# A second attention walked by quads of heads, with column sums of a split operand, and a residual epilogue inside the steps

## The chip, the core and the metric

The kernel runs on one core of a Trainium2 chip. The metric is device time in microseconds (us) for one execution, from launch to end. Below, PE is the matrix engine (PEld its weight loads), DVE the vector engine, ACT the scalar engine, POOL is GpSimd, SP the engine that only issues transfers. Each engine works through its own instruction stream in order; between engines there are semaphores.

## What is computed

Two transformer layers on 8 x 256 tokens of width 256. Layer 0 is a causal attention with 16 heads of 16 and a gated feed-forward with a Hadamard transform. Layer 1 is the part that matters here: a second attention with 16 heads of 128, and a mixture of 32 experts of which each token takes 8. The second attention's output is unusual: the probabilities are summed over the queries, and each value vector is scaled by the sum of its own key.

```python
# _L1_attn_ref
qkv = jnp.einsum('bsh,hf->bsf', x, w_qkv)      # 3 x 16 heads x 128
scores = jnp.einsum('bhqd,bhkd->bhqk', q, k) / jnp.sqrt(jnp.float32(D_HEAD))
probs = jax.nn.softmax(scores, axis=-1)
values = jnp.einsum('bhqk,bhkd->bhkd', probs, v)   # column sum of probs, times v
out = jnp.einsum('bsf,fh->bsh', values, w_o)
```

The last lines join the two branches of layer 1: silu(expert output) x attention output + the residual.

## The kernel before

The program has four blocks: layer 0 (to about 450 us in the profile), normalisation and routing (to 555), the routed experts (to 826), and the second attention with the epilogue (`attention1`, to the end). The blocks are separated by barriers. The change lies in `attention1`, with small parts in the blocks before it.

`attention1` does 64 steps of one head and one group g of 512 tokens (two sequences): head by head, four groups in each. The engines' order is written out by hand; eight steps form the body of a hardware loop (`drive`, lines 1359 to 1366). Every fp32 operand of a matmul is split into a rounded part ("hi") and a rest ("lo"), and three matmuls make one product (`split3`, lines 691 to 693).

In a step PE makes Q and K of the step (psQ, psK), the out projection of the step before (psO), its column sums (psC), the scores (psS, two sequences), and V (psV). ACT makes the hi parts (L1512, L1506), the exponentials with row sums (L1518) and the first half of the scaled probabilities (L1523). DVE makes the lo parts (L1541, L1543, L1558), the row maxima (L1594) and the second half of the probabilities (L1553). The column sums are eight passes over a column of ones with the probabilities as weights (L1462); the projected, unscaled values come out of psO, and DVE multiplies them by the sums, token by token, and adds them to `s1`, four instructions of 128x256 in each step (L1569).

Beside that POOL gathers the experts' rows, two of 128 KB in each step (L1414, into four buffers), and DVE mixes them with the router's weights (L1585). POOL also splits the next head's weights, 128x1024, hi and lo (L1394, L1396), once in a head, behind the gathers of the third group. SP loads the heads' raw weights, two buffers, as the splits free them, and issues the reload of the residual (2 MB). The silu, the product and the residual add form an epilogue behind the last step (`tail`, L1532, L1603, L1607, and L1444 on POOL).

Of the kernel before, what the change touches and what calls it, by code (L numbers as in the profile page):

```python
# [5 lines left out]
P = 128  # L6
ALU = mybir.AluOpType
ACT = mybir.ActivationFunctionType
AX = mybir.AxisListType
# [31 lines left out]
def layer0(nc, ctx, t, x2, x2_dram, w):  # L41
# [56 lines left out]
    stats_ok, aggr_ok, veps_ok, rstd_ok, xn_ok = (sem(n) for n in ("stats_ok", "aggr_ok", "veps_ok", "rstd_ok", "xn_ok"))  # L98
# [13 lines left out]
    x2_stored = t["x2_stored"]  # L112
# [327 lines left out]
    def _(dve):  # L440
        def x_stats(a):
            for i in range(2):
                m = dve.bn_stats(stats[:, i], of_batch(x2, a)[:, D * i:D * (i + 1)])
            m.then_inc(stats_ok, 1)
            dve.wait_ge(stats_ok, a.n + 1)
# [3 lines left out]
            m.then_inc(aggr_ok, 1)  # L449
            dve.wait_ge(aggr_ok, a.n + 1)  # L450
            dve.tensor_scalar(veps[:], mv[:, :, 1], EPS, None, ALU.add).then_inc(veps_ok, 1)
# [248 lines left out]
def normalise_and_route(nc, ctx, t, x2, xhi, xlo, routed, args):  # L700
# [22 lines left out]
    score = sb("score", [P, NT, NE])  # L723
# [8 lines left out]
    above = sb("above", [P, NT, 8, 8])  # L732
    equal = sb("equal", [P, NT, 8, 8])
# [13 lines left out]
    work = sb("shared_work", [P, 3, 512])  # L747
# [265 lines left out]
    def _(dve):  # L1013
# [10 lines left out]
        dve.wait_ge(t["x2_stored"], 16 * 8)  # L1024
# [101 lines left out]

class Tile:
# [14 lines left out]
def routed_experts(nc, ctx, t, routed):  # L1142
# [7 lines left out]
    w, ids, owner = routed["w"], routed["ids"], routed["owner"]  # L1150
    xg = sb("xg", [P, RING, 256])
# [136 lines left out]

POOL_SUMS = 4


class Step:


    def __init__(self, i, k):
        self.i, self.k = i, k
        self.n = 8 * i + k
        self.g = k % 4
        self.par = (k // 4) % 2
        self.head = 2 * i + k // 4  # L1300

    def back(self, j):
        return Step(self.i, self.k - j)


def attention1(nc, ctx, t, xhi, xlo, s1, f, x2, x2_dram, routed, args, out):
# [5 lines left out]
    NH, NP = 16, 8  # L1312
# [5 lines left out]
    def sem(name):  # L1318
        return ctx.enter_context(nc.semaphore(name))

    raw = sb("raw_head", [P, 2, 1024])
    whi = sb("head_hi", [P, 2, 1024], F32R)
    wlo = sb("head_lo", [P, 2, 1024], F32R)
    ohi = [sb("q1_hi", [P, 512], F32R), sb("k1_hi", [P, 512], F32R)]
    olo = [sb("q1_lo", [P, 512], F32R), sb("k1_lo", [P, 512], F32R)]
# [4 lines left out]
    first = sb("probs_first", [P, 2, 256])  # L1330
    probs = sb("probs", [P, 2, 256])
    one = sb("one", [P, 1])
    csum = sb("csum", [P, 4])
    vhi = sb("val_hi", [P, 512], F32R)
    vlo = sb("val_lo", [P, 512], F32R)
    ps = lambda n: ctx.enter_context(nc.psum_tensor(n, [P, 512], F32))
    psQK, psV, psS, psC, psO = [ps("psQ1"), ps("psK1")], ps("psV1"), [ps("psS10"), ps("psS11")], ps("psC1"), [ps("psO0"), ps("psO1")]

    zeros = sb("zeros", [P, 1024])
    gidx = sb("gidx", [P, 2, 8], I32)  # L1340
    gw = sb("gw", [P, 2, 8])
    yg = sb("yg", [P, 4, 256])
    mix = sb("mix", [P, 2, 256])
    gidx_ok, gw_ok, mixed, f_ok = (sem("a1_" + n) for n in ("gidx_ok", "gw_ok", "mixed", "f_ok"))
    wait_done = t["wait_done"]
    gathered = [sem(f"a1_gathered{i}") for i in range(4)]
    raw_in = [sem("head_in0"), sem("head_in1")]
    x2_in = sem("x2_in")
    silf_ok, prod_ok, sum_ok, out_stored = sem("silf_ok"), sem("prod_ok"), sem("sum_ok"), sem("out_stored")
    two = lambda z, k: z[:, 2 * k:2 * k + 2].rearrange("p t d -> p (t d)")  # L1350
    whi_ok, wlo_ok, v_ok, scores_ok, max_ok, exp_ok, rden_ok, first_ok, probs_ok, c_ok, csum_ok, vhi_ok, vlo_ok, o_ok, acc_ok, zeroed = (
        sem("a1_" + n) for n in ("whi_ok", "wlo_ok", "v_ok", "scores_ok", "max_ok", "exp_ok", "rden_ok", "first_ok", "probs_ok",
                                 "c_ok", "csum_ok", "vhi_ok", "vlo_ok", "o_ok", "acc_ok", "zeroed"))
    p_ok = [sem("a1_q_ok"), sem("a1_k_ok")]
    phi_ok = [sem("a1_qhi_ok"), sem("a1_khi_ok")]
    plo_ok = [sem("a1_qlo_ok"), sem("a1_klo_ok")]
    block = ctx.enter_context(nc.Block())

    def drive(eng, step, tail):

        for k in range(8):
            step(Step(0, k))
        with eng.Fori(1, NH // 2) as i:
            for k in range(8):
                step(Step(i, k))
        tail(Step(NH // 2, 0))

    exists = lambda n: not isinstance(n, int) or n >= 0

    @block.sync  # L1370
    def _(sp):
        def load(head_i, par, uses):
            wait(sp, wlo_ok, 2 * (uses - 2) + par + 1)
            src = args["heads"][2 * head_i + par]
            sp.dma_start(raw[:, par], src).then_inc(raw_in[par], 16)
        for par in range(2):
            load(0, par, 1)
        sp.dma_start(x2[:], x2_dram.rearrange("(i p) d -> p i d", p=P)).then_inc(x2_in, 16)
        with sp.Fori(1, NH // 2) as i:
            for par in range(2):  # L1380
                load(i, par, i + 1)
        for k in range(NP):
            sp.wait_ge(sum_ok, k + 1)
            sp.dma_start(out.rearrange("(i p) d -> p i d", p=P)[:, 2 * k:2 * k + 2], f[:, 2 * k:2 * k + 2]).then_inc(out_stored, 16)
        sp.wait_ge(out_stored, 16 * NP)

    @block.gpsimd
    def _(pool):
        def split(i, par):
            if isinstance(i, int) and i == 0 and par == 1:  # L1390
                pool.wait_ge(wlo_ok, 1)
            pool.wait_ge(raw_in[par], 16 * (i + 1))
            wait(pool, o_ok, 8 * i + 4 * par - 4)
            pool.tensor_tensor(whi[:, par], raw[:, par], zeros[:, 0:raw.shape[2]], ALU.add).then_inc(whi_ok, 1)  # L1394
            pool.wait_ge(whi_ok, 2 * i + par + 1)
            pool.tensor_tensor(wlo[:, par], raw[:, par], whi[:, par].bitcast(F32), ALU.subtract).then_inc(wlo_ok, 1)  # L1396

        def of_tile(buf, s):
            return buf[:, s.head] if isinstance(s.head, int) else buf[:, bass.ds(s.head, 1)].rearrange("p o k -> p (o k)")

        def gather(s):

            if s.g == 0:
                wait(pool, mixed, 8 * s.head - 8)
                pool.sem_inc(wait_done, 1)
                pool.tensor_copy(gidx[:, s.par], of_tile(routed["slots"], s)).then_inc(gidx_ok, 1)
                pool.tensor_copy(gw[:, s.par], of_tile(routed["weights"], s)).then_inc(gw_ok, 1)
                pool.wait_ge(gidx_ok, s.head + 1)
                pool.sem_inc(wait_done, 1)
            for j in range(2):  # L1410
                q = (2 * s.k + j) % 4
                wait(pool, mixed, 2 * s.n + j - 3)
                pool.sem_inc(wait_done, 1)
                pool.indirect_dma_start(yg[:, q], None, routed["y_dram"],  # L1414
                                        bass.IndirectOffsetOnAxis(ap=gidx[:, s.par, 2 * s.g + j:2 * s.g + j + 1], axis=0)).then_inc(gathered[q], 16)

        def add_tile(s):
            pool.wait_ge(mixed, 8 * s.head + 8)
            dst = of_tile(f, s)
            pool.tensor_tensor(dst, mix[:, s.par], dst, ALU.add).then_inc(f_ok, 1)  # L1420

        def step(s, last=False):
            gather(s)
            if s.g == 2 and exists(s.n - 4):
                add_tile(s.back(4))
            if s.g == 2 and not last:
                nxt = Step(s.i, s.k + 4)
                split(nxt.i if nxt.k < 8 else nxt.i + 1, nxt.par)

        pool.memset(one[:], 1.0).then_inc(zeroed, 1)  # L1430
        pool.memset(zeros[:], 0.0).then_inc(zeroed, 1)
        pool.wait_ge(zeroed, 2)
        for k in range(8):
            step(Step(0, k))
        with pool.Fori(1, NH // 2 - 1) as i:
            for k in range(8):
                step(Step(i, k))
        for k in range(8):
            step(Step(NH // 2 - 1, k), last=k >= 4)
        add_tile(Step(NH // 2, -4))  # L1440
        pool.wait_ge(x2_in, 16)
        for k in range(POOL_SUMS):
            pool.wait_ge(prod_ok, k + 1)
# [288 lines left out]
```

## Time and profile before

| | |
|---|---|
| median of 3 runs | 1408.08 us (1405.96 to 1412.36) |
| the profiled execution | 1412.6 us, span 1410.8 us |
| mean granted clock of PE | 0.942 of full speed |
| busy over the span | PE 89%, PEld 81%, DVE 73%, ACT 49%, POOL 35% |
| second attention, 835 to 1390 us | PE 530.6 us, DVE 463.7, ACT 282.5, POOL 205.7, clock 0.95 |

The span is from the first to the last instruction; the execution's own time has 1.8 us more around it. A busy share says how long an engine had an instruction in work, not that it set the pace; a granted clock of 1.0 is 2.4 GHz, of 0.5 it is 1.2 GHz. In the rows further down, a line's number is that of the code above, `<-` joins what is written to what is read, and what stands in brackets at the end of a timeline's row is the engine's idle time in front of the instruction and what ended it.

### The profile page before, as it was taken

The page shows a single profiled execution, that of the slowest core. Times are in us where ns is not written, and L with a number is a line of the kernel's source. Part 1 is how long each engine was busy: PE and PEld are TensorE (multiplying, and loading weights), DVE is VectorE, ACT ScalarE, POOL GpSimd, SP SyncE. Part 2 cuts the span into 40 slices and gives each one's busy share as a digit, 9 for nine tenths or more (in the row PEclk, how much of TensorE's full clock was granted, in tenths as well). Part 3 has the DMA queues.
Part 4 walks back from the last instruction along what each step waited for, and adds up shares of the span by engine and source line. Part 5 has one row for each costly group of instructions (what it writes and reads, how often), then busy time and mean ns, then how long its engine had stood idle before and what let it go on. Part 6 is the DMA issues. An engine that isn't in the chain of part 4 may idle for free. (4 is left out here: it accounts for less than half of the span.)

```text
span 1410.8 us, 28967 instructions
## 1 busy us (share of the span) xinstructions
PE 1250.9 (89%) x8690; PEld 1147.7 (81%) x8691; DVE 1027.8 (73%) x2375; ACT 688.0 (49%) x2083; POOL 491.9 (35%) x486
## 2 busy tenths in 40 slices
PE   1599999999996678899999969999999999999995
PEld 0599999999996456799999858888888888888884
DVE  5366666666664697866666658888888888888888
ACT  2265656565563346344444435555555555455544
POOL 6111111111111323566666513333343334333432
PEclk8699999999998788999999989999999999999998
DMA  5220221122111900455555851111111111111102
GB/s 184 75 70 22 69 84 50 33 81 82 35 55 51 404 17 20 134 170 170 170 167 171 141 168 45 46 46 45 45 45 45 45 45 48 41 45 46 35 26 71
DMA packets 82475, 117.88 MB, mean 84 GB/s; under 512 B 12272, under 2 KB 66160, under 8 KB 82416
## 3 DMA queue, kind: packets, MB, share of 16 engines
q1 hardware_dynamic: 66528, 77.33, 16.4%
q0 software_dynamic: 13824, 37.77, 10.7%
q10 hardware_dynamic: 2064, 2.10, 0.4%
q8 instruction: 25, 0.41, 0.1%
q14 instruction: 34, 0.28, 0.1%
HBM read 81.50 MB, written 35.65 MB: 83 GB/s over the span
## 5 line engine op out<-in xcount | busy, mean ns | idle before, releaser
L1414 POOL DMA_INDIRECT yg<-y_scratch,gidx x128 | 122.4, 956 | 343.6 <-DVE mix L1585 321.0
L1518 ACT ACTIVATE e<-psS,negmax 128x256 f32<-128x256 f32 x256 | 118.0, 473 | 240.8 <-DVE negmax L1594 240.8
L1189 POOL DMA_INDIRECT xg<-xn_scratch,ids x160 | 154.3, 964 | 105.4 <-PE psXr L1202 89.6
L1211 PE MATMUL psGr<-xT,wgu 128*128 128x128 f32 x1280 | 172.0, 278 | 8.5 <-ACT xT L1231 7.2
L1211 PEld LDWEIGHTS psGr<-xT,wgu 128*128 128x128 f32 x1280 | 157.5, 194 | 11.0 <-ACT xT L1231 8.6
L582 POOL TENSOR_TENSOR hlo<-hid,hhi 128x256 fp32r<-128x256 f32 x64 | 47.2, 737 | 339.3 <-ACT hhi L393 339.3
L376 ACT ACTIVATE e<-psS,negmax 128x128 f32<-128x128 f32 x128 | 47.0, 368 | 161.0 <-DVE negmax L487 156.9
L1594 DVE TENSOR_REDUCE negmax<-psS 128x2 f32<-128x512 f32 x128 | 88.5, 691 | 48.6 <-PE psS L693 47.0
L1553 DVE SCALAR_TENSOR_TENSOR probs<-e,rden,probs_first 128x256 f32<-128x256 f32 x128 | 93.5, 771 | 21.0 <-ACT probs_first L1523 20.1
L1569 DVE SCALAR_TENSOR_TENSOR s<-psO,csum,s 128x256 f32<-128x256 f32 x256 | 106.2, 477 | 2.3
L1220 PE MATMUL psDr<-expert_w,hid_r 128*128 x320 | 96.5, 383 | 0.4 <-DVE hid_r L1265 0.4
L1231 ACT ACTIVATE xT<-psXr 128x256 f32<-128x256 f32 x160 | 61.3, 383 | 67.9 <-PE psXr L1202 67.7
L1236 ACT ACTIVATE sil_r<-psGr 128x128 f32<-128x128 f32 x160 | 44.3, 277 | 95.2 <-PE psGr L1211 95.2
L1260 DVE COPY wgu<-expert_w 128x512 f32 x160 | 68.9, 431 | 28.9 <-issue 20.1
L691 PE MATMUL psS<-k_hi,q_hi 128*128 128x256 f32 x256 | 83.7, 327 | 3.2 <-DVE k_lo L1543 2.8
L1462 PEld LDWEIGHTS psC<-one,probs 128*128 128x128 f32 x512 | 64.0, 196 | 24.2 <-DVE probs L1553 24.2
L1265 DVE TENSOR_TENSOR hid_r<-psGr,sil_r 128x128 f32<-128x128 f32 x160 | 46.4, 290 | 50.7 <-ACT sil_r L1236 46.8
L1462 PE MATMUL psC<-one,probs 128*128 128x1 f32 x512 | 64.0, 246 | 21.2 <-DVE probs L1553 21.2
L693 PE MATMUL psS<-k_hi,q_lo 128*128 128x256 f32 x256 | 78.0, 305 | 0.0
L692 PE MATMUL psS<-k_lo,q_hi 128*128 128x256 f32 x256 | 77.7, 304 | 0.0
L486 DVE TENSOR_REDUCE negmax<-psS 128x1 f32<-128x128 f32 x128 | 36.6, 286 | 54.7 <-PE psS L251 54.3
L691 PE MATMUL psC<-eThi,vhi 128*128 128x256 f32 (+1 forms) x256 | 74.8, 292 | 1.0 <-DVE eTlo L491 0.9
(278 smaller groups left out, 4342.1 us busy)
## 6 DMA issues: line engine op xcount, KB each, us to landing
y_scratch<-y SPq DMA_DIRECT2D x160, 128.0 KB, 1.7
expert_w<-in_experts SPq DMA_DIRECT2D x4, 3072.0 KB, 24.9
raw_head<-in_heads SPq DMA_DIRECT2D x16, 512.0 KB, 3.3
q_stack<-qk_scratch SPq DMA_DIRECT2D x96, 64.0 KB, 2.5
k_stack<-qk_scratch SPq DMA_DIRECT2D x96, 64.0 KB, 2.3
qk_scratch<-qch SPq DMA_DIRECT2D x8, 512.0 KB, 3.0
qk_scratch<-kch SPq DMA_DIRECT2D x8, 512.0 KB, 3.2
xg<-xn_scratch,ids POOLq DMA_INDIRECT x160, 3.0
```

Of the source, the lines that this page charges most:

```text
L691: mm(out, a_hi, b_hi, start=start, stop=False, skip_group_check=skip)
L692: mm(out, a_hi, b_lo, start=False, stop=False, skip_group_check=skip)
L693: return mm(out, a_lo, b_hi, start=False, stop=stop, skip_group_check=skip)
L1189: pool.indirect_dma_start(xg[:, n % RING], None, routed["xn_dram"], bass.IndirectOffsetOnAxis(ap=ids[:, n:n + 1], axis=0)).then_inc(gather ...
L1211: m = pe.matmul(psG[b.k % 2][:, P * j:P * (j + 1)], wgu[:, b.k % 2, 256 * c + P * j:256 * c + P * (j + 1)], xT[:, b.k % 2, c * P:(c + 1) * ...
L1220: pe.matmul(psD[b.k % 2][:, 0:256], hid[:, b.k % 2], w[:, bass.ds(owner_of(pe, regs, b), 1), 512:768].rearrange("p o n -> p (o n)"), start ...
L1414: pool.indirect_dma_start(yg[:, q], None, routed["y_dram"], bass.IndirectOffsetOnAxis(ap=gidx[:, s.par, 2 * s.g + j:2 * s.g + j + 1], axis ...
L1462: last = mm(psC[:, c:c + 1], probs[:, c // 2, P * (c % 2):P * (c % 2 + 1)], one[:], start=True, stop=True)
L1518: m = act.activation(e[:, c], psS[b][:, 256 * i:256 * i + 256], ACT.Exp, bias=negmax[:, c:c + 1], accum_out=den[:, c:c + 1])
L1553: m = dve.scalar_tensor_tensor(probs[:, b], e[:, 2 * b + 1], rden[:, 2 * b + 1:2 * b + 2], first[:, b], ALU.mult, ALU.add)
L1569: m = dve.scalar_tensor_tensor(dst, psO[i // 2][:, 256 * (i % 2):256 * (i % 2) + 256], csum[:, i:i + 1], dst, ALU.mult, ALU.add)
L1594: dve.tensor_reduce(negmax[:, 2 * b:2 * b + 2], psS[b][:].rearrange("p (i k) -> p i k", i=2), AX.X, ALU.max, negate=True).then_inc(max_ok, 1)
```

## The change

`attention1` is rewritten. What is new in it:

- The 64 steps go by quads of heads: for each quad, for each of the four groups, its four heads (`Step`). All steps are written out, without hardware loops. The weights of eight heads have buffers (`slot`), so a quad's weights stay while the four groups pass.
- The out projection of four heads adds up in psO; DVE moves it to `s1` once in four steps, with two instructions of 128x512 (`accumulate`).
- The values are scaled ahead of the projection: the probabilities are split into hi (ACT) and lo (POOL), two matmuls with a 128x128 matrix of ones as weights give the sums of the columns, the same in every partition; ACT copies them to SBUF, DVE multiplies V by them (`scale_values`), ACT and POOL split the product (`vals_hi`, `vals_lo`, two buffers).
- The lag of the stages grows: a step's column sums and V come two steps later on PE, its out projection three steps later.
- Heads 0 to 3 are split by ACT (hi) and DVE (lo) at the beginning, heads 4 to 15 by ACT (hi) and POOL (lo) at `split_step`. The raw weights have four buffers; the first four heads are loaded at the start of the expert block, ahead of its stores on SP. For this the routing block's scratch tiles and the raw weights share one buffer.
- The gathers have seven buffers and are spread over 58 steps (`gathers_by`); they are added straight to the expert output tile, so the copies of indices and weights and the tile adds on POOL go.
- The silu becomes a tanh and a product (`gate`), and gates, products and residual adds stand inside steps 51 to 67 for each group of tiles.

Outside, in layer 0 two semaphores become one, with counts doubled. The core of the diff:

```diff
@@ class Step
+    def __init__(self, n):
+        self.n = n
+        self.quad, self.g = n // 16, n % 16 // 4
+        self.head = 4 * self.quad + n % 4
+        self.slot = self.head % 8
+        self.turn = 4 * self.quad + self.g
+        self.opens, self.closes = n % 4 == 0, n % 4 == 3
+def gathers_by(n):
+    return 0 if n < 0 else min(128, -(-128 * (n + 1) // MIXED_BY))     # MIXED_BY = 58
+def split_step(head):
+    return 16 * (head // 4 - 1) + 4 + 3 * (head % 4)
@@ routed_experts, sync
+        for q in range(4):
+            sp.dma_start(raw[:, q], heads[q]).then_inc(routed["raw_in"][q % 2], 16)
         drive(sp, step, 0)
@@ attention1, gpsimd
+        def weights_lo(head):
+            pool.wait_ge(whi_ok, head + 1)
+            pool.tensor_tensor(wlo[:, head % 8], raw[:, head % 4], whi[:, head % 8].bitcast(F32), ALU.subtract).then_inc(wlo_ok, 1)
+        def probs_lo(s):
+            pool.wait_ge(phi_ok, s.n + 1)
+            pool.tensor_tensor(plo[:], probs[:], phi[:].bitcast(F32), ALU.subtract).then_inc(plo_ok, 1)
+        def values_lo(s):
+            pool.wait_ge(vshi_ok, s.n + 1)
+            pool.tensor_tensor(vslo[:, s.n % 2], vs[:], vshi[:, s.n % 2].bitcast(F32), ALU.subtract).then_inc(vslo_ok, 1)
...
+        for n in range(STEPS + 3):
+            if real(n - 2):
+                probs_lo(real(n - 2))
+            if real(n - 3):
+                values_lo(real(n - 3))
+            for m in range(gathers_by(n - 1), gathers_by(n)):
+                gather(m)
+            for head in range(4, NH):
+                if split_step(head) == n:
+                    weights_lo(head)
...
@@ attention1, tensor
+        def column_sums(s):
+            wait(pe, csum_ok, s.n)
+            pe.wait_ge(plo_ok, s.n + 1)
+            mm(psC[:], ones[:], phi[:], start=True, stop=False)
+            mm(psC[:], ones[:], plo[:], start=False, stop=True).then_inc(c_ok, 1)
...
+        for n in range(STEPS + 3):
+            if real(n):
+                queries(real(n))
+                keys(real(n))
+            if real(n - 2):
+                column_sums(real(n - 2))
+                values(real(n - 2))
+            if real(n - 3):
+                out_proj(real(n - 3))
+            if real(n):
+                scores(real(n))
@@ attention1, scalar
+        for n in range(STEPS + 3):
+            if real(n - 1):
+                exps(real(n - 1))
+            if 1 <= n + 1 < 4:
+                weights_hi(n + 1)
+            if real(n):
+                queries_hi(real(n))
+                keys_hi(real(n))
+            if real(n - 2):
+                copy_sums(real(n - 2))
+            if real(n - 1):
+                first_probs(real(n - 1))
+            if real(n - 2):
+                values_hi(real(n - 2))
+            if real(n - 1):
+                probs_hi(real(n - 1))
+            for head in range(4, NH):
+                if split_step(head) == n:
+                    weights_hi(head)
+            if n in gate_step:
+                gate_tanh(gate_step.index(n))
@@ attention1, vector
+        for n in range(STEPS + 4):
+            if real(n - 1):
+                row_max(real(n - 1))
+            if real(n - 4) and real(n - 4).closes:
+                accumulate(real(n - 4))
+            if 1 <= n + 1 < 4:
+                first_weights_lo(n + 1)
+            for m in range(gathers_by(n - 2), gathers_by(n - 1)):
+                mix_in(m)
+            if real(n - 1):
+                reciprocals(real(n - 1))
+            if real(n):
+                queries_lo(real(n))
+                keys_lo(real(n))
+            if real(n - 2):
+                scale_values(real(n - 2))
+            if real(n - 1):
+                add_probs(real(n - 1))
...
```

## Rows read from the trace of the kernel before

**Rows 1.** Waits of PE, 835 to 1395: us in total, times, longest.

```profile
PE psC L1462 <- DVE probs L1553: 21.2, 15, 1.5
```

**Rows 2.** Busy us (instructions) of PE, PEld, DVE, ACT, POOL; clock, DMA share, GB/s.

```profile
837.92:1386.98 549.06, 525.28 (x3139) 472.26 (x3140) 460.73 (x938) 281.21 (x820) 205.71 (x199) 0.95 0.14 43
926.20:931.80 5.60, 5.60 (x20) 5.01 (x20) 3.91 (x10) 2.15 (x9) 2.24 (x4) 0.50 0.36 123
```

**Rows 3.** Timeline of PE over one step: start, us, instruction.

```profile
1109.73 0.28 PE L691 MATMUL psO<-head_hi,val_hi 128*128 128x256 f32 x1
...
1111.17 0.95 PE L1462 MATMUL psC<-one,probs 128*128 128x1 f32 x8
1111.97 0.36 PE L691 MATMUL psS<-k_hi,q_hi 128*128 128x256 f32 x1
...
1113.49 0.40 PE L691 MATMUL psV<-x_hi,head_hi 128*128 128x512 f32 x1
...
1114.88 0.39 PE L691 MATMUL psQ<-x_hi,head_hi 128*128 128x512 f32 x1
...
1117.61 0.28 PE L691 MATMUL psO<-head_hi,val_hi 128*128 128x256 f32 x1
```

**Rows 4.** Timeline of DVE and POOL, single instructions of the second attention.

```profile
914.98 0.68 DVE L1543 TENSOR_TENSOR k_lo<-psK,k_hi 128x512 fp32r<-128x512 f32 x1
...
921.45 3.39 DVE L1553 SCALAR_TENSOR_TENSOR probs<-e,rden,probs_first 128x256 f32<-128x256 f32 x2 [0.36 <-ACT probs_first L1523]
922.12 2.44 POOL L1396 TENSOR_TENSOR head_lo<-raw_head,head_hi 128x1024 fp32r<-128x1024 f32 x1
...
925.37 0.67 DVE L1543 TENSOR_TENSOR k_lo<-psK,k_hi 128x512 fp32r<-128x512 f32 x1
...
935.48 0.69 DVE L1543 TENSOR_TENSOR k_lo<-psK,k_hi 128x512 fp32r<-128x512 f32 x1 [0.61 <-ACT k_hi L1512]
...
1031.76 0.67 DVE L1543 TENSOR_TENSOR k_lo<-psK,k_hi 128x512 fp32r<-128x512 f32 x1
...
1039.20 0.68 DVE L1543 TENSOR_TENSOR k_lo<-psK,k_hi 128x512 fp32r<-128x512 f32 x1
...
1094.35 0.95 POOL L1414 DMA_INDIRECT yg<-y_scratch,gidx  x1 [0.30 <-issue]
...
1108.66 0.88 DVE L1553 SCALAR_TENSOR_TENSOR probs<-e,rden,probs_first 128x256 f32<-128x256 f32 x2
```

**Rows 5.** Timeline of ACT in the last step.

```profile
1389.95 0.47 ACT L1518 ACTIVATE e<-psS,negmax 128x256 f32<-128x256 f32 x1 [3.17 <-DVE negmax L1594]
...
1391.76 0.61 ACT L1506 ACTIVATE val_hi<-psV 128x512 fp32r<-128x512 f32 x1
...
1392.52 0.91 ACT L1523 ACTIVATE probs_first<-e,rden 128x256 f32<-128x256 f32 x2
```

**Rows 6.** Groups of instructions by line, 835 to 1395: busy us, mean ns, idle before.

```profile
L1585 DVE SCALAR_TENSOR_TENSOR mix<-yg,gw,mix 128x256 f32<-128x256 f32 x112 | 53.7, 480 | 7.2 <-DVE mix L1585 1.8
```

**Rows 7.** One line's instructions: ns shortest/median/longest, first and last start.

```profile
L1444 POOL TENSOR_TENSOR x<-x,x_again x4: 1257/1645/1709, 1396.8 to 1401.7; 128x512 f32<-128x512 f32 x4
```

**Rows 8.** Chain of waits where the second attention begins: start, us, what.

```profile
826.27 3.34 DMA raw_head<-in_heads
...
829.63 1.06 ACT head_hi L1527
...
830.72 1.24 DVE head_lo L1622
```

**Rows 9.** Issues of transfers, 555 to 570 and 826 to 840: median us to landing.

```profile
xg<-xn_scratch,ids POOLq DMA_INDIRECT x11, 3.0
...
yg<-y_scratch,gidx POOLq DMA_INDIRECT x4, 6.5
```

**Rows 10.** Timeline of DVE at the end.

```profile
1389.22 1.41 DVE L1594 TENSOR_REDUCE negmax<-psS 128x2 f32<-128x512 f32 x2 [0.58 <-PE psS L693]
...
1407.54 0.69 DVE L1607 TENSOR_TENSOR x<-x,x_again 128x512 f32<-128x512 f32 x1
```

More of the change, by code:

```diff
@@ L1341, in attention1 @@
[L1341 to L1356, printed above, removed]
@@ L1357, in attention1 @@
-    block = ctx.enter_context(nc.Block())
[L1359 to L1368, printed above, removed]
+    first = sb("probs_first", [P, 512])
+    probs = sb("probs", [P, 512])
+    phi = sb("probs_hi", [P, 512], F32R)
+    plo = sb("probs_lo", [P, 512], F32R)
+    ones = sb("ones_r", [P, P], F32R)
@@ L1370, in _, with real @@
+    mixed, tanh_ok, gf_ok, prod_ok, pool_sum, dve_sum = (sem(n) for n in ("mixed", "tanh_ok", "gf_ok", "prod_ok", "pool_sum", "dve_sum"))
+    x2_dma, out_stored = t["x2_dma"], sem("out_stored")
+    tiles = lambda z, g, h: z[:, 4 * g + 2 * h:4 * g + 2 * h + 2].rearrange("p t d -> p (t d)")
+    gate_step = (51, 55, 59, 61)
+    block = ctx.enter_context(nc.Block())
+    def real(n):
+        return Step(n) if 0 <= n < STEPS else None
     @block.sync
     def _(sp):
[L1372 to L1385, printed above, removed]
+        def load(head):
+            if head < 8:
+                sp.wait_ge(wlo_first, head - 3)
+            else:
+                sp.wait_ge(wlo_ok, head - 7)
+            sp.wait_ge(raw_in[head % 2], 16 * (head // 2))
+            sp.dma_start(raw[:, head % 4], args["heads"][head]).then_inc(raw_in[head % 2], 16)
@@ new lines, in store @@
+        def store(g, h):
+            dst = out.rearrange("(i p) d -> p i d", p=P)[:, 4 * g + 2 * h:4 * g + 2 * h + 2]
+            sp.dma_start(dst, f[:, 4 * g + 2 * h:4 * g + 2 * h + 2]).then_inc(out_stored, 16)
+        for head in range(4, 8):
+            load(head)
+        sp.dma_start(x2[:], x2_dram.rearrange("(i p) d -> p i d", p=P)).then_inc(x2_dma, 16)
+        for head in range(8, NH):
+            load(head)
+        for g in range(3):
+            for h in range(2):
+                sp.wait_ge(pool_sum, 2 * g + h + 1)
+                store(g, h)
@@ L1387, in _ @@
+        for h in range(2):
+            sp.wait_ge(dve_sum, h + 1)
+            store(3, h)
+        sp.wait_ge(out_stored, 16 * 8)
     @block.gpsimd
     def _(pool):
[L1389 to L1443, printed above, removed]
-            pool.tensor_tensor(two(f, k), two(f, k), two(x2, k), ALU.add).then_inc(sum_ok, 1)
+        def weights_lo(head):
+            pool.wait_ge(whi_ok, head + 1)
+            pool.tensor_tensor(wlo[:, head % 8], raw[:, head % 4], whi[:, head % 8].bitcast(F32), ALU.subtract).then_inc(wlo_ok, 1)
@@ new lines, in residual @@
+        def residual(g, h):
+            pool.wait_ge(prod_ok, 2 * g + h + 1)
+            pool.tensor_tensor(tiles(f, g, h), tiles(f, g, h), tiles(x2, g, h), ALU.add).then_inc(pool_sum, 1)
+        pool.memset(ones[:].bitcast(F32), 1.0)
+        for n in range(STEPS + 3):
[8 more added lines that the diff above has]
+                    weights_lo(head)
+            if n == 54:
+                pool.wait_ge(x2_dma, 16 * 9)
+            for g in range(3):
+                if n == 56 + 4 * g:
+                    residual(g, 0)
+                if n == 57 + 4 * g:
+                    residual(g, 1)
@@ L1508, in step, with weights_hi @@
[L1508 to L1512 removed]
+        def weights_hi(head):
+            act.wait_ge(raw_in[head % 2], 16 * (head // 2 + 1))
+            if head >= 8:
+                act.wait_ge(o_ok, 16 * (head // 4 - 2) + 13 + head % 4)
+            act.activation(whi[:, head % 8], raw[:, head % 4], ACT.Copy).then_inc(whi_ok, 1)
@@ L1534, in _, with values_hi, probs_hi, gate_tanh @@
-        drive(act, step, tail)
+        def values_hi(s):
+            act.wait_ge(vs_ok, s.n + 1)
+            wait(act, o_ok, s.n - 1)
+            act.activation(vshi[:, s.n % 2], vs[:], ACT.Copy).then_inc(vshi_ok, 1)
+        def probs_hi(s):
+            act.wait_ge(probs_ok, s.n + 1)
+            wait(act, c_ok, s.n)
+            act.activation(phi[:], probs[:], ACT.Copy).then_inc(phi_ok, 1)
+        def gate_tanh(g):
+            act.wait_ge(mixed, 32 * g + 32)
+            wait(act, gf_ok, 2 * g)
+            for h in range(2):
+                act.activation(th[:, h], tiles(f, g, h), ACT.Tanh, scale=0.5).then_inc(tanh_ok, 1)
@@ L1545, in reciprocals, with mix_in @@
+        def mix_in(m):
+            tile, k = source_of(m)
+            dve.wait_ge(gathered[m % RECENT], 16 * (m // RECENT + 1))
+            wait(dve, mixed, m - 1)
+            dve.scalar_tensor_tensor(f[:, tile], yg[:, m % RECENT], routed["weights"][:, tile, k:k + 1], f[:, tile], ALU.mult, ALU.add).then_inc(mixed, 1)
         def reciprocals(s):
@@ L1626, in build @@
+        dve.wait_ge(x2_dma, 16 * 9)
+        for h in range(2):
+            dve.wait_ge(prod_ok, 6 + h + 1)
+            dve.tensor_tensor(tiles(f, 3, h), tiles(f, 3, h), tiles(x2, 3, h), ALU.add).then_inc(dve_sum, 1)
 def build(nc, args, out):
```

301 lines of the change are left out of this document (143 added, 158 removed).

## The prediction

> **What bounds the kernel now.** I read the profiled execution: 1412.6 us with a span of 1410.8; the runs shown have a median of 1408.1, so my sum is made on 1412.6 and the difference taken off the median. First the waits of PE in the second attention: only one is long, the column sums waiting for the probabilities, 21.2 us in 15 waits [rows 1]. Then the busy time by stage: from the first to the last k_lo the stage lasts 549.06 us, PE is busy 525.3 of them at a mean granted clock of 0.95 [rows 2]. Those are 63 steps, so 8.72 each. Then one undisturbed step on PE's timeline: out projection at 1109.73, the next one at 1117.61, so 7.88 with PE never idle: out projection 1.44, column sums 0.80, scores 1.52, V 1.39, Q and K together 2.73 [rows 3]. So 63 x 7.88 = 496.4 us are PE's own work, and 52.6 us are lost, in the 15 places where a weight split falls.
>
> What happens there is seen on three timelines. GpSimd's weight split (head_lo, 128x1024) begins at 922.12 and takes 2.44. VectorE's two probability instructions, which also read two SBUF operands, begin at 921.45 and take 3.39 in all instead of the 0.88 of an undisturbed pair [rows 4]. PE waits for them; then it runs at the half level: from 926.20 to 931.80 the granted clock is 0.50, 1.2 in place of 2.4 GHz [rows 2]. 52.6 / 15 = 3.5 us per event, of which 1.4 is idle (21.2 / 15) and 2.1 the slow clock behind it.
>
> **The steps of PE afterwards.** Q, K, V, scores and out projection keep their count and shape. The eight 128x1 passes of the column sums (0.80) go; two 512-wide matmuls with a constant matrix come. The twelve 512-wide ones of Q and K take 2.73, 0.228 each, so 0.46. A step is 7.88 - 0.80 + 0.46 = 7.54, and 63 x 7.54 = 475.0 where today it is 549.06. If nothing stalls, **-74.0 us**.
>
> **What could stall it, engine by engine.** Durations: ACT's four exponentials run from 1389.95 to 1391.76 (1.81), a 512-wide copy 0.61, the first probabilities 0.91 [rows 5]. VectorE: 1.41 for the two row maxima, 0.68 per 512-wide split, 0.48 per mix, 0.88 per probability pair [rows 4, 6, 10]. GpSimd: a 512-wide two-operand instruction 1.26 undisturbed, a gather 0.95 + 0.30 of issue, a 1024-wide split 2.44 [rows 4, 7]. Per step that makes ACT 1.81 + 0.91 + 5 x 0.61 = 5.8, VectorE 1.41 + 3 x 0.68 + 2.2 x 0.48 + 0.88 + 0.2 + a quarter of 1.4 = 5.9, GpSimd 2 x 1.26 + 2.2 x 1.25 = 5.3 (128 gathers in 58 steps are 2.2 a step). None reaches 7.54. The four scalings of the old accumulation leave VectorE; two 512-wide adds every fourth step replace them.
>
> Next the order. Let 0 be the start of the column sums of head-step n-2 on PE (program step n). Sums end at 0.45, V at 1.85; ScalarE copies the sums until 1.3, makes the first probabilities of n-1 until 2.2; VectorE scales the values 2.05 to 2.75, adds the probabilities until 3.6; ScalarE splits the values until 3.4 and the probabilities until 4.2; GpSimd's probs_lo of n-1 runs 4.3 to 5.55. PE wants it for the next column sums at 7.54: 2.0 us of slack. In the same way k_lo of the next step is ready at 9.0 to 10 while the scores want it at 10.8, and vals_lo is ready at 6.8 while the out projection wants it at 9.4. All waits look back at least one step, with **one exception**.
>
> The exception is the weight split of heads 4 to 15. Both halves are put at the same program step: ScalarE's head_hi at the very end of it, behind the split of the probabilities, and GpSimd's head_lo also at its end. But GpSimd runs its step n with data of step n-1, so it is there at about 1.5, after its gathers, and stands at the wait until ScalarE has done head_hi, 4.2 + 1.06 [rows 8] = 5.3. Then head_lo takes 2.44, to 7.8. Behind it in GpSimd's queue stands probs_lo of n-1, which could have begun at 4.3: it runs 7.85 to 9.1, and PE's column sums, wanted at 7.54, start at 9.2. **PE idles 1.7 us in each of 12 steps.** VectorE's mix, which waits since 5.5 for the same operands' path as at 922, may slip in between head_lo and probs_lo (0.4), which makes 2.1. I take 1.9.
>
> By the Trainium skill, SBUF — State Buffer, "Who interferes with whom", a VectorE instruction with two SBUF inputs and a GpSimd one that reads SBUF exclude each other, whole instructions at a time. The probability pair of rows 4 agrees with that (2.5 us longer beside a 2.44 us split). By that rule the mix goes between and the idle is 2.1 each time, 12 x 0.2 = 2.4 us more than my sum; without any exclusion it is 1.7, 2.4 us less.
>
> What idle of that size costs is in the rows of before: 1.4 idle was followed by 2.1 of slow clock on average, but unevenly: the k_lo of 925.37 comes 10.39 behind the one before it and 10.11 ahead of the next, the one of 1031.76 only 7.44 ahead of the next [rows 4]. So 12 x (1.9 + 2.1) = **+48 us**; ends: 12 x 1.7 = 20 where the clock holds, 12 x (2.1 + 3.2) = 64 where each event is like that of 925.37 (10.39 + 10.11 - 2 x 7.88 = 4.74, less 1.5 idle, is 3.2).
>
> **The remaining terms.** Entry of the second attention: today PE waits for the first head's load (3.34), ScalarE's split (1.06) and VectorE's (1.24), until 831.96 [rows 8]. The loads now lie in the expert stage, so the load goes: **-3.4**. The clearing of the sums (under that load today) goes too, for nothing. The first three steps have no V or out projection to cover the chain k_hi, k_lo, and carry the splits of heads 1 to 3 (1.06 + 1.24 each) in front of it on ScalarE and VectorE; today's first steps are also long; I take **+5**, 0 to 10.
>
> Expert stage: 2 MB of head weights are issued on SP as the first gathers start. A gather there lands in 3.0; at 826 to 840, beside 2 MB of reload and the head loads, they took 6.5 [rows 9]. The first expert tile waits for it: **+3.5**, 0 to 7 (7 if the first stored tiles, which queue on SP behind the loads, are late as well).
>
> End: today from the last row maxima (1389.22 and 0.7 later, so the scores end at about 1390.0) to the end are 20.8, with eight combines behind the last step [rows 10]. Then: maxima and exponentials 2.0, rest of the last probabilities to 5.1 (they wait for step 62's sums), probs_lo 6.5, sums and copy 7.5, V and scaling 9, split 11.1, out projection 12.7, accumulation 14.2, two products 15.6, two adds 16.9, and 2.6 for the store as today (from the end of the last add, 1408.23, to 1410.8 [rows 10]): 19.5, plus 2 for a PE at half clock: **+1**, -2 to +4. The tanh gates, products and residual adds, now inside steps 51 to 65: two-operand instructions that delay maxima by 0.8 or GpSimd by 0.5 under slacks of about 1 and 2: **+1.5**, 0 to 6. The merged counters and shared buffers change no instruction's size: 0.
>
> **Sum:** -74.0 + 48 - 3.4 + 5 + 3.5 + 1 + 1.5 = -18.4 us. Span 1392.4, own time 1394.2, on the median 1408.1 - 18.4 = **1390 us**. With the ends of the unknown terms it lies between 1356 and 1414, mostly 1368 to 1406.
>
> **Rivals.**
> *A. The stall is small.* If PE's clock holds at these 12 idles, or head_hi comes earlier than ScalarE's order gives, the term is 20 or less: 1362; with no stall at all 1342. For: the 7.44 behind 1031.76; PE works without pause before each idle, and now has 12, not 15, in 64 steps. Against: the whole chain probs_hi, head_hi, head_lo, probs_lo is fixed by program order, 3.5 us longer than without the split against 2.0 of slack.
> *B. Ordinary steps stall too, and it is slower.* Twelve of the 58 gathering steps have three gathers (128 - 2 x 58 = 12). GpSimd's work is then 6.3 us; if the gathers come late enough that the mix, and with it q_lo and k_lo, miss the scores by 1.4, each costs the 3.5 of today's events: 12 x 3.5 = 42, 1432. From six such steps on (18.4 / 3.5 = 5.3) nothing is gained. For: the mix stands in front of reciprocals, q_lo and k_lo on VectorE; k_lo has about 1 us of slack. Against: gathers land some 3 us after issue [rows 9] and are used about 5 us after it.
> *C. A little in every step.* The two new GpSimd instructions (2.5 us a step) hold the mixes back; if k_lo is then late by 0.3 in each of 50 steps, +15: 1405, no change. Against: that slack again; a stall of 0.3 has no clock behind it in the rows.
>
> **Chances.** Forecast 0.56, A 0.17, B 0.15, C 0.12. The range should leave out A's end with no stall and most of B: 1355 to 1413. Of the forecast's own range about nine tenths lie more than 0.5% (7 us, about what can be told apart here) below 1408, the rest within it; C is mostly within; B slower. Faster 0.70, same 0.14, slower 0.16.
>
> **What would show it.** PE's waits: no column-sum wait on VectorE's probabilities any more, instead 12 waits on GpSimd's probs_lo of 1.6 to 2.2, at program steps 5, 8, 11, 14 and so on, each one step behind a head_lo, with half clock behind most of them; step lengths of 7.5 elsewhere; GpSimd idle for about 4 us in front of each head_lo, released by ScalarE's head_hi. First Q about 2.4 us after the stage begins. It is wrong if steps without a split are longer than 7.8, if PE waits for k_lo or vals_lo, or if the 12 waits are missing.

## The result, and the profile after

The changed kernel takes 1354.0 us (median of four runs, 1353.2 to 1354.8), the kernel before in the same comparison 1409.1 us (1406.0 to 1412.4): a ratio of 0.961, 95% interval 0.959 to 0.963. It is faster, by 55 us, three times the 18 that I forecast, and 1354.0 lies one microsecond below the low end of the range. The profiled execution has an own time of 1353.7 us against 1412.6.

The page's line of busy time and shares, of the changed kernel:

```profile
PE 1197.6 (89%) x8306; PEld 1089.0 (81%) x8307; DVE 973.4 (72%) x2095; ACT 773.3 (57%) x2225; POOL 607.6 (45%) x549
```

PE's share is 89% as before: work and idle shrank together. ScalarE and GpSimd have more to do (57% after 49%, 45% after 35%), and both are still far from full; where GpSimd holds PE up all the same, it is by the order of its instructions.

PE's waits from 820 to 1352, columns as in [rows 1] (in all, times, longest):

```profile
PE psC L1500 <- POOL probs_lo L1422: 23.0, 14, 2.3
PE psQ L691 <- DVE head_lo L1606: 5.3, 1, 5.3
PE psS L691 <- DVE q_lo L1637: 5.3, 2, 4.0
PE psS L691 <- DVE k_lo L1641: 1.5, 1, 1.5
PE psO L691 <- POOL vals_lo L1426: 0.7, 1, 0.7
```

The line of [rows 1] is gone. In its place the column sums wait for GpSimd's probs_lo: 12 times for 1.62 to 1.64 us in the run of the steps, and twice (1.20 and 2.32) in the last column sums, when no new step begins any more (the drain). The other lines are the entry, the first three steps and the very end.

Now the stretches, columns as in [rows 2]: the steady steps, and the 5.5 us behind the first of the 12 idles.

```profile
855.41:1321.47 466.06, 446.53 (x2622) 392.61 (x2621) 394.86 (x639) 347.22 (x919) 314.01 (x257) 1.00 0.17 50
874.46:880.00 5.54, 5.54 (x37) 5.06 (x36) 5.47 (x10) 3.82 (x10) 3.78 (x4) 1.00 0.30 102
```

The granted clock is 1.00 over 466 us with 12 idles in them, where [rows 2] had 0.95, and 0.50 behind one event. The timeline of PE at the first of them, with the column sums before it, and over the next two steps:

```profile
864.69 0.40 PE L1500 MATMUL psC<-probs_hi,ones_r 128*128 128x512 f32 x1
...
873.91 0.47 PE L1500 MATMUL psC<-probs_hi,ones_r 128*128 128x512 f32 x1 [1.62 <-POOL probs_lo L1422]
874.22 0.40 PE L1501 MATMUL psC<-probs_lo,ones_r 128*128 128x512 f32 x1
874.46 0.39 PE L691 MATMUL psV<-x_hi,head_hi 128*128 128x512 f32 x1
...
881.44 0.40 PE L1500 MATMUL psC<-probs_hi,ones_r 128*128 128x512 f32 x1
...
888.88 0.40 PE L1500 MATMUL psC<-probs_hi,ones_r 128*128 128x512 f32 x1
```

V behind the idle takes 0.39, the full level. An undisturbed step is 888.88 - 881.44 = 7.44. The stalled sums come 9.22 behind the sums before them and the next ones 7.53 behind the stalled ones, so a stall costs 9.22 + 7.53 - 2 x 7.44 = 1.87 in all: 1.78 in its own step, which is all that the expectations below count, and 0.09 in the next. The chain of waits that leads to it (start, us, what):

```profile
868.31 0.63 ACT probs_hi L1571
868.94 0.96 ACT head_hi L1532
...
869.97 2.40 POOL head_lo L1418
872.37 1.41 POOL probs_lo L1422
...
873.91 0.47 PE psC L1500
```

Probs_hi was ready at 868.94, and probs_lo, which needs nothing else, started 3.43 us later, behind head_lo, which had itself stood waiting for head_hi.

Stretch by stretch, with the stretches cut at the same instructions in both traces (us; forecast and measured are changes against before):

| stretch | before | after | measured | forecast |
|---|---|---|---|---|
| to the first expert gather | 555.89 | 552.27 | -3.6 | 0 |
| from there to the attention's first instruction | 270.4 | 274.1 | +3.7 | +3.5 |
| to the first Q | 5.8 | 2.4 | -3.4 | -3.4 |
| first Q to the end of the last scores | 557.8 | 502.1 | -55.7 | -19.5 |
| to the end | 20.9 | 21.0 | +0.1 | +1 |

The 3.6 us in front are not read as the change's: in the variants below, which are the same program up to there, the first gather begins anywhere from 551.8 to 554.7, so an execution alone moves it by 3 us; whether a small rest belongs to the merged counters these runs do not tell apart. The 36 us that were not forecast are all in the fourth stretch.

### The profile page after: what moved, and what is told of

It reads as the page before. It is cut to its first block and busy times, and to the rows that moved or that the text cites. A ratio compares the mean times of both kernels' runs of the same rounds, so it can differ in the third digit from the quotient of the medians.

```text
span 1351.9 us, 27233 instructions
## 1 busy us (share of the span) xinstructions
PE 1197.6 (89%) x8306; PEld 1089.0 (81%) x8307; DVE 973.4 (72%) x2095; ACT 773.3 (57%) x2225; POOL 607.6 (45%) x549
## 5 line engine op out<-in xcount | busy, mean ns | idle before, releaser
L1422 POOL TENSOR_TENSOR probs_lo<-probs,probs_hi 128x512 fp32r<-128x512 f32 x64 | 86.6, 1353 | 113.0 <-ACT probs_hi L1571 112.9
L1431 POOL DMA_INDIRECT yg<-y_scratch,slots x128 | 122.8, 959 | 30.6 <-issue 25.9
L1629 DVE SCALAR_TENSOR_TENSOR x<-yg,weights,x 128x256 f32<-128x256 f32 x128 | 129.1, 1052 | 0.7 <-DMA yg<-y_scratch,slots 0.7
L1426 POOL TENSOR_TENSOR vals_lo<-vals,vals_hi 128x512 fp32r<-128x512 f32 x64 | 91.8, 1434 | 2.1 <-ACT vals_hi L1566 2.1
L691 PE MATMUL psS<-k_hi,q_hi 128*128 128x256 f32 x256 | 73.1, 285 | 6.8 <-DVE q_lo L1637 5.3
L692 PE MATMUL psS<-k_lo,q_hi 128*128 128x256 f32 x256 | 72.9, 285 | 0.0
L693 PE MATMUL psS<-k_hi,q_lo 128*128 128x256 f32 x256 | 72.8, 284 | 0.0
L691 PE MATMUL psG<-xhi,up_hi 128*128 128x256 f32 x256 | 72.5, 283 | 0.3 <-DVE hid L498 0.3
```

What stands on the lines that cost most here:

```text
L691: mm(out, a_hi, b_hi, start=start, stop=False, skip_group_check=skip)
L692: mm(out, a_hi, b_lo, start=False, stop=False, skip_group_check=skip)
L693: return mm(out, a_lo, b_hi, start=False, stop=stop, skip_group_check=skip)
L1422: pool.tensor_tensor(plo[:], probs[:], phi[:].bitcast(F32), ALU.subtract).then_inc(plo_ok, 1)
L1426: pool.tensor_tensor(vslo[:, s.n % 2], vs[:], vshi[:, s.n % 2].bitcast(F32), ALU.subtract).then_inc(vslo_ok, 1)
L1431: pool.indirect_dma_start(yg[:, m % RECENT], None, routed["y_dram"], bass.IndirectOffsetOnAxis(ap=routed["slots"][:, tile, k:k + 1], axis= ...
```

## The experiments

**Theory 1** (the idles) was that the 12 idles come from the order alone: head_lo stands in front of probs_lo on GpSimd while it waits for ScalarE. **Theory 2** (the clock) was that PE's clock fell in the kernel before because narrow one-column passes stood behind its idle; the rival was that idle length or the new order decides.

**One: head_lo a program step later, whole or in halves.** Edit on GpSimd, whole:

```diff
-                if split_step(head) == n:
+                if split_step(head) + 1 == n:
                     weights_lo(head)
```

and in 512-wide halves (`weights_lo` takes the half, and the second one raises the semaphore):

```diff
-                if split_step(head) == n:
-                    weights_lo(head)
+                if split_step(head) + 1 == n:
+                    weights_lo(head, 0)
+                if split_step(head) + 2 == n:
+                    weights_lo(head, 1)
```

Expected, whole: 

> GpSimd's head_lo is issued one program step later, behind the two or three gathers of that step, so that it no longer waits for ScalarE's head_hi in front of probs_lo. Theory 1 (the 12 idles of the column sums come only from that wait, and each costs 1.78 us in all): they go, 12 x 1.78 = 21 us, 1333 us, and steps are 7.44 throughout. Rival (head_lo takes 2.4 us of operands that VectorE's probability pair and mixes want too, so it is late wherever it stands): a new idle of 0.5 to 1 us at the next column sums or at the scores, 12 x 0.5 to 1.0, 1339 to 1345 us. Rival 2 (GpSimd has no room left in a step): as before, 1354 us.

Expected, halves: 

> As the kernel with the split one step later, but head_lo in two 512-wide halves of some 1.25 us, behind the gathers of the first and of the second program step after head_hi. Theory 1: no idle at all at the split, 1333 us. Rival (collision with VectorE's two-operand instructions): half as much per place, but at twice as many places; if the delay stays under the 1.8 us of slack in front of the column sums, nothing is left of it, 1333, and the kernel with whole splits is slower than this one by 6 to 12 us.

Measured: 1335.2 us whole (1334.0 to 1335.3) and 1334.8 in halves (1331.3 to 1336.3), 0.946 and 0.945 of the kernel before. PE's waits for the column sums, first the whole split, then the halves:

```profile
PE psC L1500 <- POOL probs_lo L1422: 6.3, 5, 2.3
```
```profile
PE psC L1505 <- POOL probs_lo L1425: 3.5, 2, 2.3
```

With the halves the 12 idles are gone and only the two of the drain are left. The whole split leaves three of 0.8 to 1.0 us, at 948, 1024 and 1167; the collision of the rival exists, in three places of twelve, and its 6 to 12 us were too many: the times of the two kernels overlap. From the first column sums to the 62nd, the changed kernel takes 476.3 us and the one with halves 456.0, 61 steps of 7.44 being 453.8. Theory 1 holds: of the 22.5 us above 61 plain steps, 20.3 went with the order; 2.2 stay with the halves, five steps of 7.6 to 7.8 above all.

**Two: what brought the clock down.** Four kernels. In the first the narrow passes come back, in the 12 stalled column sums alone and on constant data, behind the wait:

```diff
             pe.wait_ge(plo_ok, s.n + 1)
+            if s.n + 1 in [split_step(head) for head in range(4, NH)]:
+                for c in range(4):
+                    mm(psC[:, c:c + 1], xhi[:, 0, P * c:P * c + P].bitcast(F32), ones[:, 0:1].bitcast(F32), start=True, stop=True)
             mm(psC[:], ones[:], phi[:], start=True, stop=False)
```

Expected: 

> Eight 128x1 passes on constant data (as many as the kernel before had in its column sums) are put between the wait and the first wide matmul in the 12 column sums that stall, and nowhere else. They cost 0.8 to 1.3 us each time by the rows of before, 10 to 16 us. Theory 2 (what took PE's clock down in the kernel before was the idle of 1.45 us together with the narrow passes behind it): the granted clock is 0.50 behind most of the 12, another 2.1 to 3.2 us each, in all 1389 to 1408 us. Rival (idle of 1.4 to 1.6 us alone decides, and the new order does not bring it down): clock 1.00 throughout, 1364 to 1370 us.

Measured: 1376.6 us (1374.9 to 1378.0), between the two ranges. Timeline of the first event, then two of the twelve stretches behind the idles (columns as in [rows 2]):

```profile
875.85 1.21 PE L1502 MATMUL psC<-ones_r,x_hi 128*128 128x1 f32 x8 [1.63 <-POOL probs_lo L1422]
```
```profile
877.15:881.85 4.70, 4.70 (x22) 4.01 (x23) 2.85 (x7) 2.00 (x4) 1.92 (x2) 0.70 0.22 59
957.12:961.82 4.70, 4.70 (x34) 4.36 (x33) 2.41 (x6) 2.73 (x6) 3.66 (x4) 1.00 0.23 66
```

The idle is the 1.63 of the changed kernel, and now the clock falls behind 7 of the 12 (means of 0.64 to 0.70), where it fell behind none; 5 stay at 1.00. That none falls without the passes is no accident of one execution: the kernel with its loads back (experiment three) has the same 12 idles, 1.61 to 1.63, in this stretch:

```profile
855.00:1330.00 475.00, 455.54 (x2679) 400.80 (x2679) 402.74 (x654) 353.50 (x935) 317.18 (x260) 1.00 0.16 49
```

The price of a fall is read from the distance of two events. From one to the next, three steps on, it is 26.67 us where the clock falls (875.85 to 902.52) and 25.07 where it does not (1010.65 to 1035.72): 1.6 us for a fall.

The second and third make the idle longer, with wide matmuls directly behind it: GpSimd does an extra subtraction into a tile that nobody reads, 512 columns wide in one kernel (shown) and 384 in the other.

```diff
             pool.wait_ge(whi_ok, head + 1)
+            pool.tensor_tensor(th[:, 0], raw[:, head % 4, 0:512], whi[:, head % 8, 0:512].bitcast(F32), ALU.subtract)
             pool.tensor_tensor(wlo[:, head % 8], raw[:, head % 4], whi[:, head % 8].bitcast(F32), ALU.subtract).then_inc(wlo_ok, 1)
```

Expected, 512: 

> GpSimd does an extra 512-wide subtraction (into a tile that nobody reads) ahead of each head_lo and behind the same wait, so the 12 idles of PE grow from 1.62 to some 2.9 us, with wide matmuls directly behind: +15 us. Theory 2 (2.7 us without wide work, idle or narrow, takes the clock down): clock 0.50 behind most of the 12, another 2.1 to 3.2 us each, 1394 to 1407 us. Rival (in the new kernel something else keeps the clock up, as the denser work around the idles): clock 1.00, 1369 us.

Expected, 384: 

> As the kernel with the longer stall, but with an extra subtraction of 384 columns, so that the 12 idles are some 2.6 us: as long as the idle of 1.63 and the narrow passes of 1.02 together in the run with the narrow passes. Theory 2, sharper (an idle with wide matmuls directly behind it spares the clock where idle plus narrow passes of the same length do not): clock 1.00 at all 12, 1354 + 12 x 1.0 = 1366 us. Rival (narrow passes count as idle, only the length without wide work decides): the clock falls at about 7 of 12, 1377 us.

Measured: 1387.6 us (1384.1 to 1388.4) with 512, below the range of theory 2 and far above the rival's 1369; 1382.3 (1379.3 to 1384.2) with 384, above both forecasts and nearer to the rival's 1377. Stretches behind two idles of the first, then of the second:

```profile
878.24:883.54 5.30, 5.30 (x21) 4.62 (x20) 2.18 (x5) 2.65 (x5) 2.50 (x3) 0.52 0.27 93
933.38:938.68 5.30, 5.30 (x37) 4.82 (x36) 3.90 (x9) 3.61 (x10) 4.11 (x5) 1.00 0.28 93
```
```profile
930.90:936.20 5.30, 5.30 (x28) 4.83 (x28) 2.36 (x6) 2.66 (x5) 3.25 (x4) 0.68 0.25 84
1203.19:1208.49 5.30, 5.30 (x36) 4.82 (x36) 3.90 (x8) 3.62 (x10) 4.52 (x5) 1.00 0.24 66
```

The clock falls behind 9 of 12 idles of 2.83 to 3.03 us, and behind 10 of 12 of 2.56 to 2.76. So the new order does not hold the clock up whatever the idle is. But my sharper form of theory 2 is out too: an idle as long as idle and narrow passes together does no less harm than these, as the rival had it. The price of a fall again, with 512: from the stalled sums to the next ones it is 9.05 us where the clock falls (905.76 to 914.81) and 7.52 where it does not (932.68 to 940.20), so 1.5; behind the first idle it is 2.6.

The fourth is the kernel before with its idle and without its narrow passes (the sums are not computed):

```diff
-                last = mm(psC[:, c:c + 1], probs[:, c // 2, P * (c % 2):P * (c % 2 + 1)], one[:], start=True, stop=True)
+                last = mm(psC[:], xhi[:, 0, 0:P], xhi[:, 0, 0:512], start=c == 0, stop=c == 3)
```

Expected: 

> The kernel before, with four 512-wide matmuls on constant data in place of the eight 128x1 passes of the column sums, behind the same waits (so the sums are not computed). Theory 2 (the clock fell because narrow passes stood behind the idle of 1.45 us): the idles stay, the granted clock is 1.00 behind most of them, and an event costs 1.5 to 1.8 us instead of 3.5: 1411 - 15 x 1.8 = 1384 us and, for the 0.13 us that four wide ones are longer, up to 8 more. If the scores behind wide matmuls start 0.1 us earlier than behind narrow ones (which is how I read the step of 7.44 instead of 7.54), a step is 7.90 and not 7.99 us. Rival (the idle alone takes the clock down in the old order): 0.50 behind 12 of 15 as before, 1412 to 1419 us.

Measured: 1393.2 us (1392.3 to 1394.9), 17 below the kernel before; just above the range of theory 2 and far below the rival's. One event and the next column sums on PE's timeline, and two stretches from the start of an event:

```profile
919.86 1.20 PE L1462 MATMUL psC<-x_hi 128*128 128x512 f32 x4 [1.43 <-DVE probs L1553]
...
928.22 1.09 PE L1462 MATMUL psC<-x_hi 128*128 128x512 f32 x4
```
```profile
919.86:924.86 5.00, 4.92 (x26) 4.03 (x27) 4.66 (x11) 1.98 (x9) 2.23 (x4) 1.00 0.38 131
987.13:992.13 5.00, 4.92 (x19) 4.18 (x20) 3.65 (x8) 1.27 (x5) 2.23 (x4) 0.66 0.42 131
```

All 15 idles of [rows 1] are still there, and the clock falls behind 4 of them instead of 12. An event with a fall takes 9.49 + 9.90 us for two steps, one without 9.49 + 8.35; a step is 7.90. So events cost 3.6 and 2.0, in all 4 x 3.6 + 11 x 2.0 = 36 us, against the 52.6 of before. My range had 1.5 to 1.8 for an event without a fall and too few falls. The kernel before has three events without a fall as well, and there the sums at 1031.29 make 9.48 + 8.35 - 2 x 7.88 = 2.07; its 12 falls cost 1.9 more each on average.

All six together (half level: a stretch in the 6 us behind the idle; the passes are counted to the start of the next instruction):

| kernel | idle of PE | what PE did directly behind it | half level behind |
|---|---|---|---|
| before | 1.45 | narrow passes, 1.2 to 1.3 us | 12 of 15 |
| before, wide in place of narrow | 1.43 | wide matmuls | 4 of 15 |
| changed | 1.62 | wide matmuls | 0 of 12 |
| changed, narrow passes in the stall | 1.63 | narrow passes, 0.9 to 1.1 us | 7 of 12 |
| changed, extra 384 columns | 2.56 to 2.76 | wide matmuls | 10 of 12 |
| changed, extra 512 columns | 2.83 to 3.03 | wide matmuls | 9 of 12 |

(The first idle of before and of its variant is 0.9.) In both orders the narrow passes behind the same idle are what parts many falls from few. Two things stay open. The passes differ from the wide matmuls in their operands too (plain fp32 in place of the rounded type), and no run parts width from type. And what else decides is not settled: the old order keeps 4 of 15 with wide matmuls behind 1.43, the new one none behind a longer idle, and of like idles 2.83 was spared three times with 512 while 2.56 was not with 384.

**Three: the early head loads.** Back to the start of the attention (the waits for them at the end of the expert stage go too):

```diff
-        for q in range(4):
-            sp.dma_start(raw[:, q], heads[q]).then_inc(routed["raw_in"][q % 2], 16)
         drive(sp, step, 0)
...
+        for head in range(4):
+            wait(sp, raw_in[head % 2], 16 * (head // 2))
+            sp.dma_start(raw[:, head], args["heads"][head]).then_inc(raw_in[head % 2], 16)
         for head in range(4, 8):
             load(head)
```

Expected: 

> The changed kernel with the first four head loads at the start of the attention again instead of the start of the expert stage. By my terms the first expert tile's gather lands 3.5 us earlier and the first Q of the attention comes 3.4 us later: no difference, 1354 us. Rival (the third and fourth load and the reload of x2 now run beside the first steps, whose gathers and splits become late): 1357 to 1362 us.

Measured: 1355.7 us (1352.5 to 1356.9), no difference. First matmul of the expert stage and first Q of the attention, in the changed kernel and then with the loads back:

```profile
558.82 0.69 PE L1207 MATMUL psXr<-ident,xg 128*128 128x128 f32 x2 [7.94 <-DMA xg<-xn_scratch,ids]
...
828.77 0.80 PE L691 MATMUL psQ<-x_hi,head_hi 128*128 128x512 f32 x1 [5.31 <-DVE head_lo L1606]
```
```profile
554.86 0.69 PE L1207 MATMUL psXr<-ident,xg 128*128 128x128 f32 x2 [4.47 <-DMA xg<-xn_scratch,ids]
...
828.67 0.80 PE L691 MATMUL psQ<-x_hi,head_hi 128*128 128x512 f32 x1 [8.75 <-DVE head_lo L1605]
```

Idle 7.94 - 4.47 = 3.5 us is what the early loads cost and 8.75 - 5.31 = 3.4 what they bring: this part of the change pays for itself and no more.

On the kernel with halves the loads were then issued one by one behind the first four stores:

```diff
             sp.dma_start(out[s.n], y[:, s.yq]).then_inc(stored[s.yq], 16)
-
-        for q in range(4):
-            sp.dma_start(raw[:, q], heads[q]).then_inc(routed["raw_in"][q % 2], 16)
+            if isinstance(s.n, int) and s.n < 4:
+                sp.dma_start(raw[:, s.n], heads[s.n]).then_inc(routed["raw_in"][s.n % 2], 16)
```

Expected: 

> The kernel with head_lo in halves, and the four head loads of the expert stage issued one by one behind the first four stored tiles instead of all ahead of the first gather. If the 3.5 us that the first gather lost to the loads are the whole price of them: 1334.8 - 3.5 = 1331 us. Rival (the later gathers or the stores pay instead, as they share the queue and the transfers): 1335 us or a little over.

Measured: 1331.4 us (1330.6 to 1332.4), and the first matmul of the expert stage has an idle of 4.49 in front of it. The loads cost only that first gather; issued a little later they are free: from the first gather to the end of the experts' last matmul it is 268.3 us, with the loads back at the attention 268.1, in the changed kernel 271.2.

**Four: the first three steps.** On top of that, ScalarE's and VectorE's splits of heads 1 to 3 go behind the splits of Q and K of their step (the same move on both engines):

```diff
-            if 1 <= n + 1 < 4:
-                weights_hi(n + 1)
             if real(n):
                 queries_hi(real(n))
                 keys_hi(real(n))
+            if 1 <= n + 1 < 4:
+                weights_hi(n + 1)
```

Expected: 

> As the kernel with halves and spread loads, and the splits of heads 1 to 3 (ScalarE's head_hi, VectorE's head_lo in the first three program steps) now stand behind q_hi, k_hi and q_lo, k_lo of their step and no longer in front of them. If the idles of 3.99 and 1.28 us at the scores of steps 1 and 2 come from these splits (1.06 + 1.23 us in the chain exponentials, split, q and k splits): about 2.3 and 1.3 us less, and no half clock behind them, 1331.4 - 4 = 1327 to 1328 us. Rival (the Q of the next step then waits for head_lo as long): 1331 us.

Measured: 1326.6 us (1326.0 to 1327.5), 0.941 of the kernel before (0.939 to 0.943), the fastest here. First scores of steps 0, 1 and 2, changed kernel and then this one:

```profile
835.54 0.36 PE L691 MATMUL psS<-k_hi,q_hi 128*128 128x256 f32 x1 [1.50 <-DVE k_lo L1641]
843.95 0.55 PE L691 MATMUL psS<-k_hi,q_hi 128*128 128x256 f32 x1 [3.99 <-DVE q_lo L1637]
853.00 0.36 PE L691 MATMUL psS<-k_hi,q_hi 128*128 128x256 f32 x1 [1.28 <-DVE q_lo L1637]
```
```profile
834.48 0.36 PE L691 MATMUL psS<-k_hi,q_hi 128*128 128x256 f32 x1 [1.50 <-DVE k_lo L1646]
840.35 0.36 PE L691 MATMUL psS<-k_hi,q_hi 128*128 128x256 f32 x1 [1.46 <-DVE q_lo L1642]
847.06 0.35 PE L691 MATMUL psS<-k_hi,q_hi 128*128 128x256 f32 x1 [0.32 <-issue]
```

The idles shrink by 2.5 and 1.0, and the matmul behind the long one no longer runs at the half level (0.55 becomes 0.36).

## Why the prediction was wrong

**The step that failed is the price of a stall.** I took 12 x (1.9 idle + 2.1 slow clock) = 48; it is 12 x 1.87 = 22.4. The number, the place and the cause of the stalls were as worked out: program steps 5, 8, 11, 14 of the first three quads, one behind each head_lo, by the chain probs_hi, head_hi, head_lo, probs_lo. The idle is 1.62, just under the low end of 1.7 to 2.1. The 2.1 of slow clock was carried over from the events of [rows 2, 4], and there I gave it to the idle alone; the narrow passes of [rows 3], 0.8 us and more, stand right behind those idles, and the change removes them. It was not all slow clock either: of the 2.07 of an event without a fall only 1.45 are idle, so some 0.6 came without it. In the changed kernel 1.87 - 1.62 = 0.25 is left in place of the 2.1, at full clock. Of the 36 us missed, 25.6 are this term. Rival A had named it, that the clock holds, and had 1362 at a chance of 0.17; what I set against it, the order that is fixed, speaks for the stall and says nothing of its price. "Half clock behind most" is the sign that was to show my step right, and it is missing.

**The ordinary step** is 7.44, not 7.54: -80.3 instead of -74.0. I had subtracted the passes' own 0.80 and not that the scores right behind them took longer, 1.52 in [rows 3]; now they take 1.44 (877.25 to 878.69). The kernel before with wide sums shows it by itself: its steps are 7.90, where adding up durations gives 7.99.

**The mix between head_lo and probs_lo.** GpSimd went straight from one to the other (869.97 + 2.40 = 872.37). What VectorE did, three mixes one after the other, in two views of one line (shortest/median/longest ns, first and last start):

```profile
L1629 DVE SCALAR_TENSOR_TENSOR x<-yg,weights,x x1: 2459/2459/2459, 870.2 to 870.2; 128x256 f32<-128x256 f32 x1
L1629 DVE SCALAR_TENSOR_TENSOR x<-yg,weights,x x2: 1480/1494/1508, 872.6 to 874.0; 128x256 f32<-128x256 f32 x2
```

A mix of 480 ns in [rows 6] lasted 2459 beside head_lo, and the next two as long as probs_lo and vals_lo beside them (1.44 and 1.47); these were only some 0.15 longer than probs_lo in the next step (1.29). So VectorE paid and PE hardly did. By the Trainium skill, SBUF — State Buffer, "Who interferes with whom", a VectorE instruction with two SBUF inputs contends with a GpSimd instruction that reads SBUF, and the port pair that they share is an exclusive lock; VectorE's three durations agree. I had made of it that a mix delays probs_lo by 0.4, and no more than 0.15 of that is seen.

**As forecast:** entry -3.4, expert stage +3.7 (3.5), end +0.1 (1). **Over-estimated:** the first three steps, +2.2 instead of +5 (the remainder of the fourth stretch), and the gates and products, nothing instead of +1.5: from the 49th column sums to the 62nd every step is 7.44. GpSimd's idle in front of a head_lo was 1.97 to 3.46, not about 4. Rivals B and C did not happen: mixes average 1052 ns now and stay hidden, and no ordinary step waits for k_lo. The sum by measured terms: -80.3 + 22.4 + 2.2 = -55.7 for the fourth stretch, and with the others (the 3.6 in front among them) -58.9, which is 1353.7 - 1412.6.

**The range.** The ends that I had named for the single terms add up to 1349 and 1422, not to 1356 and 1414: the range was narrower than its own terms, and the measured time lies between the two low ends.

## What to carry over

A loss that is measured behind an idle belongs to the idle and to what runs directly behind it; before it is carried over to another order, see whether that order keeps both. Where an engine's queue serves the critical chain, an instruction with a late input goes behind the chain's next instruction, in pieces that fit the engine's free time: here moving each split of a head gave 19 us in all. A load issued early was free here only when nothing urgent was issued right behind it.

## What was not expected of the hardware

With the same idle of 1.4 to 1.6 us, PE's granted clock fell behind 12 of 15 or 7 of 12 where 128x1 passes followed, and behind 4 of 15 or 0 of 12 where 512-wide matmuls did. A fall costs 1.5 to 1.6 us in the variants and 1.9 on average in the kernel before. An idle of PE also costs a little where the clock stays: in the kernel with wide sums the four matmuls behind it take 921.14 - 919.86 = 1.28 us to the next instruction instead of 0.93; in the changed kernel the two sums take 0.55 (873.91 to 874.46) instead of 0.47.
